# TensorE's transposes placed one by one among the products of a neighbouring layer, in both sweeps of an audio tower

### Which function is being tuned?

```python
h = blur_pool(x)                                # max of neighbours, 3-tap blur, stride 2: (8, 1500, 256)
h = h + attn(layernorm(h))
h = h + ffn(layernorm(h))

def attn(x):                                    # a test-time-trained memory of two layers
    keys, queries, values = x @ Wk, x @ Wq, x @ Wv
    alr = sigmoid(x @ Wlr + blr) * 0.1
    def lmm(Ws, bs, x):
        for i in range(2): x = x + silu(x @ Ws[i] + bs[i])
        return x
    # gradient of sum(alr * mean((lmm(Ws, bs, keys) - values)**2)) over all tokens, for Ws and bs
    nWs, nbs = adamw_step(Ws, gWs), adamw_step(bs, gbs)
    return lmm(nWs, nbs, queries)

def ffn(x):                                     # eight experts of three layers, mixed by a softmax gate
    w = softmax(mean(x, axis=0) @ Wr + br)
    h = relu(bn(einsum('bfd,edh->bfeh', x, W1) + b1))
    h = relu(bn(einsum('bfeh,ehk->bfek', h, W2) + b2))
    y = einsum('bfeh,ehd->bfed', h, Wo) + bo
    return einsum('bfed,fe->bfd', y, w)
```

### What was edited?

In the first sweep `layer` takes a function `turn` and issues one transpose behind each half k of each product: those of dz1 stand in the layer k, those of x1 in the layer dx, those of xn in the layer z1. A group's first transpose carries the waits that stood before the group, its last one the semaphore; the fourth stands behind the layer's last product. In the second sweep the two transposes of the second norm stand in the first half (m = 0) of the second expert layer, and those of q1 in the first half of the first expert layer. The layer's own semaphore is still raised by its last product. The other engines' programs are unchanged.

```diff
-                def product(dst, left, right, start=True, stop=True):
+                def product(dst, left, right, stop=True, turn=None):
                     n = 0
                     for k in range(KT):
                         for h, g in ((HI, HI), (HI, LO), (LO, HI)):
                             n += 1
-                            last = mm(dst, left(h, k), right(g, k), start=start and n == 1,
+                            last = mm(dst, left(h, k), right(g, k), start=n == 1,
                                       stop=stop and n == 3 * KT, skip_group_check=True)
+                        if turn is not None:
+                            turn(k)
                     return last
...
-                def layer(dst, turned_in, w, l=None):
+                def layer(dst, turned_in, w, filled, l=None, turn=None):
                     for a in range(2):
                         out = dst[0:TOK, a * D:(a + 1) * D]
                         last = product(out, lambda h, k: turned_in[:, a, h, k, :], lambda h, k: w[:, h, k, :],
-                                       stop=l is None)
+                                       stop=l is None,
+                                       turn=None if turn is None else lambda k: turn(a, k) if (a, k) != (1, 1) else None)
                         if l is not None:
                             last = mm(out, bias_on[:, :], bias[:, l, :], start=False, stop=True, skip_group_check=True)
-                    return last
+                    last.then_inc(filled, 1)
+                    if turn is not None:
+                        turn(1, 1)
...
+                    def turn_xn(a, k):
+                        if (a, k) == (0, 0):
+                            pe.wait_ge(xn_ready, s.n(NORM))
+                        last = transpose(p_k, xn[:, s.slot(NORM, 3)], a, k)
+                        if (a, k) == (1, 1):
+                            last.then_inc(xt_filled, 1)
...
-                        layer(p_z0, xt, w_z, 0).then_inc(z0_filled, 1)
-                        layer(p_k, xt, w_k).then_inc(k_filled, 1)
-                    if s.has(BACK):
-                        pe.wait_ge(dz1_ready, s.n(BACK))
-                        transposes(p_z1, dz1).then_inc(dz1t_filled, 1)
+                        layer(p_z0, xt, w_z, z0_filled, l=0)
+                        layer(p_k, xt, w_k, k_filled, turn=turn_dz1 if s.has(BACK) else None)
...
-                        layer(p_dx, dz1_t, w_1t).then_inc(dx_filled, 1)
-                    if s.has(CUR):
-                        pe.wait_ge(x1_ready, s.n(CUR))
-                        pe.wait_ge(gates0_ready, s.n(CUR))
-                        transposes(p_z0, x1[:, s.slot(CUR, 2)]).then_inc(x1t_filled, 1)
+                        layer(p_dx, dz1_t, w_1t, dx_filled, turn=turn_x1 if s.has(CUR) else None)
...
-                        layer(p_z1, x1_t, w_1, 1).then_inc(z1_filled, 1)
-                    if s.has(NORM):
-                        pe.wait_ge(xn_ready, s.n(NORM))
-                        transposes(p_k, xn[:, s.slot(NORM, 3)]).then_inc(xt_filled, 1)
+                        layer(p_z1, x1_t, w_1, z1_filled, l=1, turn=turn_xn if s.has(NORM) else None)
...
# second sweep
-                    if not alone(s):
-                        normed_transposes(s)
...
-                        layer(s, 1, p_2, ffn_w[1], lambda h, k: h1s[:, h, k, :], l2_filled)
+                        layer(s, 1, p_2, ffn_w[1], lambda h, k: h1s[:, h, k, :], l2_filled,
+                              turn=(lambda k: turn_normed(s, k)) if turns_normed(s) else None)
...
-                        transposes(p_t, q1[:, b % 3, :]).then_inc(q1t_filled, 1)
...
                         layer(s, 0, p_1, ffn_w[0],
-                              lambda h, k: xt_use[:, h, k, at, :].rearrange("p b t -> p (b t)"), l1_filled)
+                              lambda h, k: xt_use[:, h, k, at, :].rearrange("p b t -> p (b t)"), l1_filled,
+                              turn=(lambda k: turn_q1(s, k)) if turns_q1 else None)
```

More of the change, by code:

```diff
@@ L807, in product, with transpose @@
                             n += 1
-                            last = mm(dst, left(h, k), right(g, k), start=start and n == 1,
+                            last = mm(dst, left(h, k), right(g, k), start=n == 1,
                                       stop=stop and n == 3 * KT, skip_group_check=True)
-                    return last
+                        if turn is not None:
+                            turn(k)
+                    return last
+                def transpose(dst, src, a, k):
+                    at = (a * KT + k) * TOK
+                    return nc.tensor.transpose(dst[:, at:at + TOK], src[:, a, k * 128:(k + 1) * 128],
+                                               eye[0:TOK, 0:TOK])
                 def transposes(dst, src):
@@ L815, in transposes @@
                         for k in range(KT):
-                            at = (a * KT + k) * TOK
-                            last = nc.tensor.transpose(dst[:, at:at + TOK], src[:, a, k * 128:(k + 1) * 128],
-                                                       eye[0:TOK, 0:TOK])
+                            last = transpose(dst, src, a, k)
                     return last
@@ L833, in layer, with turn_dz1, turn_x1 @@
                         last = product(out, lambda h, k: turned_in[:, a, h, k, :], lambda h, k: w[:, h, k, :],
-                                       stop=l is None)
+                                       stop=l is None,
+                                       turn=None if turn is None else lambda k: turn(a, k) if (a, k) != (1, 1) else None)
                         if l is not None:
                             last = mm(out, bias_on[:, :], bias[:, l, :], start=False, stop=True, skip_group_check=True)
-                    return last
+                    last.then_inc(filled, 1)
+                    if turn is not None:
+                        turn(1, 1)
                 def step(s):
                     first = isinstance(s.b, int) and s.b * PAIRS + s.t == BACK
+                    def turn_dz1(a, k):
+                        if (a, k) == (0, 0):
+                            pe.wait_ge(dz1_ready, s.n(BACK))
+                        last = transpose(p_z1, dz1, a, k)
+                        if (a, k) == (1, 1):
+                            last.then_inc(dz1t_filled, 1)
+                    def turn_x1(a, k):
+                        if (a, k) == (0, 0):
+                            pe.wait_ge(x1_ready, s.n(CUR))
+                            pe.wait_ge(gates0_ready, s.n(CUR))
+                        last = transpose(p_z0, x1[:, s.slot(CUR, 2)], a, k)
+                        if (a, k) == (1, 1):
+                            last.then_inc(x1t_filled, 1)
+                    def turn_xn(a, k):
+                        if (a, k) == (0, 0):
+                            pe.wait_ge(xn_ready, s.n(NORM))
+                        last = transpose(p_k, xn[:, s.slot(NORM, 3)], a, k)
+                        if (a, k) == (1, 1):
+                            last.then_inc(xt_filled, 1)
                     if s.has(CUR):
@@ L846, in step @@
                             pe.wait_ge(x1t_ready, s.n(CUR + 1))
-                        layer(p_z0, xt, w_z, 0).then_inc(z0_filled, 1)
-                        layer(p_k, xt, w_k).then_inc(k_filled, 1)
-                    if s.has(BACK):
-                        pe.wait_ge(dz1_ready, s.n(BACK))
-                        transposes(p_z1, dz1).then_inc(dz1t_filled, 1)
+                        layer(p_z0, xt, w_z, z0_filled, l=0)
+                        layer(p_k, xt, w_k, k_filled, turn=turn_dz1 if s.has(BACK) else None)
+                    elif s.has(BACK):
+                        for a in range(2):
+                            for k in range(KT):
+                                turn_dz1(a, k)
                     if s.has(CUR):
@@ L860, in step @@
                         pe.wait_ge(dz1t_ready, s.n(BACK))
-                        layer(p_dx, dz1_t, w_1t).then_inc(dx_filled, 1)
-                    if s.has(CUR):
-                        pe.wait_ge(x1_ready, s.n(CUR))
-                        pe.wait_ge(gates0_ready, s.n(CUR))
-                        transposes(p_z0, x1[:, s.slot(CUR, 2)]).then_inc(x1t_filled, 1)
+                        layer(p_dx, dz1_t, w_1t, dx_filled, turn=turn_x1 if s.has(CUR) else None)
+                    elif s.has(CUR):
+                        for a in range(2):
+                            for k in range(KT):
+                                turn_x1(a, k)
                     if s.has(BACK):
@@ L869, in step @@
                         pe.wait_ge(x1t_ready, s.n(CUR))
-                        layer(p_z1, x1_t, w_1, 1).then_inc(z1_filled, 1)
-                    if s.has(NORM):
-                        pe.wait_ge(xn_ready, s.n(NORM))
-                        transposes(p_k, xn[:, s.slot(NORM, 3)]).then_inc(xt_filled, 1)
```

(75 more changed lines are left out.)

### What did one profiled run look like?

One profiled execution on the slowest core, in us unless ns is written; L12 is line 12 of the kernel. 1 busy time (PEld: TensorE's weight loads), 2 busy tenths in 40 slices (PEclk: granted clock), 3 DMA queues, 4 the chain that ended last, 5 costly groups with the idle time before them and its releaser, 6 DMA issues.

```text
span 2634.6 us, 45685 instructions
## 1 busy us (share of the span) xinstructions
PE 2525.8 (96%) x15540; PEld 2260.1 (86%) x15540; DVE 1620.8 (62%) x3318; ACT 1602.5 (61%) x2806; POOL 742.5 (28%) x843
## 2 busy tenths in 40 slices
PE   2999999999569999999999999999999999999998
PEld 2999999999458888888888888888888888888887
DVE  3777777776656656565565656556565665656554
ACT  2666666666346656666665666666666666666665
POOL 5888888885340011011001101001011001101100
PEclk9999999999779999999999999999999999999999
DMA  3232322221330021111012111011211012111000
GB/s 125 98 112 107 112 103 100 98 92 57 106 100 25 24 63 32 54 42 39 27 33 64 32 49 46 9 58 32 64 32 44 21 33 63 32 55 34 24 9 9
DMA packets 82029, 148.85 MB, mean 56 GB/s; under 512 B 5327, under 2 KB 74802, under 8 KB 79794
## 3 DMA queue, kind: packets, MB, share of 16 engines
q1 hardware_dynamic: 81794, 145.97, 17.1%
HBM read 72.22 MB, written 49.15 MB: 46 GB/s over the span
## 4 chain that ended last, share of the span: by engine, by line
PE 71%; POOL 1%; issue 0%; DVE 0%; DMA 0%; SPq 0%; ACT 0%; ACTq 0%; DVEq 0%; POOLq 0%
PE p L1407 61%; PE p_z L1407 7%; PE p_t L1413 2%; PE p_z L1460 1%; POOL ffn_w L1178 0%; DMA acc<-in_L_ffn_W_dram 0%; PE p_z L1474 0%; POOL rstd L1161 0%; POOL feat L1172 0%; SPq L1127 0%; POOL var_eps L1156 0%; SPq L1088 0%; DVE ffn_w L1390 0%; PE p_z L1470 0%; DVE xn L1356 0%
## 5 line engine op out<-in xcount | busy, mean ns | idle before, releaser
L1407 PEld LDWEIGHTS p<-ffn_w,h2s 128*125 128x125 f32 x4608 | 580.2, 186 | 26.7 <-issue 5.2
L1407 PE MATMUL p<-ffn_w,h2s 128*125 128x256 f32 x4608 | 600.6, 283 | 2.2 <-DVE h2s L1284 2.2
L1407 PE MATMUL p<-h1s,ffn_w 128*128 128x500 f32 x2304 | 566.1, 394 | 1.6 <-DVE h1s L1284 1.6
L1407 PE MATMUL p<-xt_use,ffn_w 128*128 128x500 f32 x2304 | 560.7, 392 | 0.0
L1284 DVE TENSOR_TENSOR h2s<-h2f,h2s 128x500 fp32r<-128x500 f32 x384 | 261.1, 680 | 416.3 <-ACT h2s L1198 414.7
L1193 ACT ACTIVATE h2f<-p,bn_shift,bn_scale 128x500 f32<-128x500 f32 x384 | 295.2, 769 | 336.2 <-PE p L1407 336.2
L1407 PEld LDWEIGHTS p<-xt_use,ffn_w 128*128 128x128 f32 x2304 | 426.1, 188 | 80.7
L1407 PEld LDWEIGHTS p<-h1s,ffn_w 128*128 128x128 f32 x2304 | 420.2, 188 | 79.0 <-DVE h1s L1284 2.0
L1284 DVE TENSOR_TENSOR h1s<-h1f,h1s 128x500 fp32r<-128x500 f32 x384 | 261.0, 680 | 215.2 <-ACT h1s L1198 210.2
L1277 DVE SCALAR_TENSOR_TENSOR acc<-p,gate,acc 125x256 f32<-125x256 f32 x768 | 330.0, 475 | 93.2 <-PE p L1407 67.5
L1193 ACT ACTIVATE h1f<-p,bn_shift,bn_scale 128x500 f32<-128x500 f32 x384 | 295.5, 769 | 44.6 <-PE p L1407 44.6
(11 more groups left out here) (214 smaller groups left out, 3627.6 us busy)
## 6 DMA issues: line engine op xcount, KB each, us to landing
xt_dram<-x_t SPq DMA_DIRECT2D x48, 500.0 KB, 3.3
x_t<-xt_dram SPq DMA_DIRECT2D x96, 250.0 KB, 7.7
xt_use<-xt_new SPq DMA_DIRECT2D x24, 1000.0 KB, 10.1
h_dram<-hbuf SPq DMA_DIRECT2D x24, 500.0 KB
res<-h_dram SPq DMA_DIRECT2D x96, 125.0 KB
out_dram<-acc SPq DMA_DIRECT2D x24, 500.0 KB
rows<-in_x_dram SPq DMA_DIRECT2D x8, 1250.0 KB
rows<-in_x_dram SPq DMA_DIRECT2D x8, 1000.0 KB
```

The lines of the kernel that those rows point to most:

```text
L1407: last = mm(dst, left(h, k), right(g, k), start=start and n == 1, stop=stop and n == 3 * KT, skip_group_check=True)
```

### How fast was the old version?

| | value |
|---|---|
| median of 3 runs | 2636.44 us |
| the profiled execution's own time | 2636.39 us |
| its span | 2634.6 us |
| mean granted TensorE clock | 0.987 |
| PE busy | 2525.8 us, 96% (15540 matmuls) |
| PEld busy | 2260.1 us, 86% (15540 weight loads) |
| VectorE (DVE) busy | 1620.8 us, 62% |
| ScalarE (ACT) busy | 1602.5 us, 61% |
| GpSimd (POOL) busy | 742.5 us, 28% |
| PE on the chain that ended last | 71% of the span |

### Faster or slower?

The edit cost 0.75% of the run time.

The kernel after takes 2657.03 us (median of 4 runs, 2654.51 to 2657.32), the kernel before 2636.46 us beside it. The ratio is 1.0075 with a 95% interval of 1.0057 to 1.0092: slower by about 20.6 us. The profiled execution after has a span of 2655.5 us against 2634.6.

A forecast was written before the change was run, and what follows sets the result against it. The prediction took TensorE to bound both sweeps and summed 2636.4 + 15 (wait for x_t) + 1 to about 2652 us, 2630 to 2661 in 8 of 10, with chances of 0.22 faster, 0.10 within 0.2%, 0.68 slower.

The forecast's parts named there:

- the mechanism as forecast: First sweep: z1_filled comes 0.32 us later, so TensorE's wait for x_t grows by that in 48 steps, +15 us.
- A transpose placed singly: Both sweeps: a lone transpose costs TensorE the same 0.107 us as in a group, so gain about zero.
- The strongest way to the other side: Lone transposes cost 0.057 us, freeing about 49 us over both sweeps, less 15: 2602 us; chance of faster 0.22.
- The reason given: Both sweeps: a transpose waits for the next weight load, which 125 columns can't cover, hence 0.107 us each.
- The layers k and dx, said to have slack: First sweep: these layers' products end 0.32 us later, but readers of p_k and p_dx have that slack.
- Stalls for xn: First sweep: stalls of early waits for xn may add 1 or 2 us.
- For the second sweep: Second sweep: q1_t and xt_new come 1.4 us later, into slack, costing 0 to 2 us.

### Why was the prediction right, and what its sum left out?

The change was forecast to slow the kernel by 15 to 16 us, to 2652 us; it took 2657.03 us, 20.6 us over the kernel before.

**The main cause.** The four transposes of xn stand among the products of the layer z1, and three of them lie ahead of its last product. So `z1_filled` is raised three transposes later. ScalarE, which works in order, evicts z1 before it casts x_t, VectorE follows, and TensorE's next layer waits for x_t: 0.55 us a step where it was 0.23. Over the first sweep that wait grew from 21.3 to 36.4 us, by 15.1 of the 20.9 us that the span grew. With xn's transposes alone put back into a group the kernel took 2641.7 us, so 15.3 of the 20.6 us came back; with them alone placed singly and all else as before it took 2655.5 us, 18.7 us over its base (the profiled span grew by 16.5 us in the first sweep and by about 3 behind it). When ScalarE and VectorE were told to make x_t ahead of z1's eviction, single and grouped transposes of xn took the same time, 2646.6 us (the new order itself lost 10 us). That is the mechanism as forecast, and the size was 0.32 us a step forecast, 0.33 measured (steps of 13.06 us with this part alone, 12.735 before).

**A transpose placed singly costs nearly what it costs in a group.** Forecast as 0.107 us each, so no gain. It held to some 0.01 us for four of them: from z1's first weight load to the load behind the last transpose it is 2.17 us with a group and 2.18 with single ones, and in the second sweep the layer with its two transposes takes 2.84 and 2.83 us. The strongest way to the other side, that a single transpose would cost only the 0.057 us of its columns and free 49 us, did not happen. The reason given was that 125 columns can't cover the next product's weight load. It fits the spacing of 0.107 us, and products of only 8 columns in the second sweep stand 0.109 us apart too; but it was not shown for transposes, since turning 64 tokens in place of 125 also stopped the transpose's own load from overlapping, and lost 0.28 us each. The Trainium skill ("TensorE: Matmul & The Clock Gate", section "LDWEIGHTS (loading the stationary operand)") gives a load's time in ns as its columns over 1.2, by which an estimate for the 128 columns of a transpose's load is 107 ns. The trace's distance of 0.107 us between the loads of two transposes agrees with it; the row of one such load is 0.14 us long, as it overlaps the next.

**The layers k and dx, said to have slack, nearly had it.** Their readers also get the bank 0.32 us later. With dz1's and x1's transposes single and xn's in a group, a step is 12.77 us against 12.735: 0.04 us, about 2 us over the sweep, where nothing was forecast. By the medians of its weight loads the readers did have the slack, to within 0.01 us: TensorE's wait for dz_t is 0.25 us where it was 0.24. The layers k and dx with their transposes each take some 0.012 us longer by themselves, which is some 0.003 us for each transpose that is placed singly.

**Stalls for xn, forecast at 1 to 2 us, did not come.** In the step looked at, the load of xn's first transpose starts right behind the layer's third load, and the list of waits has none for these transposes but one of 13.9 us ahead of the first layer, as before. The term was wrong, though its size was covered by others.

**What the sum missed.** The step grew by 0.366 us in all (13.10 against 12.735), which is 16.9 us from the first group of dz1's transposes to the last. The rest of the first sweep's 19.0 us, 2.1 us, lies ahead of the first group. Some 1.6 of it come in the first full step, where TensorE's granted clock fell: from the start of the z0 layer to the fourth transpose of dz1 it is 5.04 us after and 3.48 before. The same stretch, 64 to 70 us, before and after (stretch, length, busy us of PE, PEld, DVE, ACT, POOL, then the granted clock, the DMA share and GB/s):

```profile
64.00:70.00 6.00, 5.78 (x47) 5.58 (x48) 5.13 (x11) 4.25 (x9) 3.81 (x3) 1.00 0.47 141
```

```profile
64.00:70.00 6.00, 5.24 (x31) 5.24 (x32) 3.79 (x7) 3.44 (x7) 3.24 (x2) 0.72 0.45 139
```

A mean of 0.72 is 1.2 GHz for a part of the stretch and 2.4 for the rest, and it got through 31 matmuls instead of 47. Ahead of it TensorE had waited 2.29 and 2.10 us with some 2 us of work between; before it had waited 2.29 and 1.78 and kept 2.4 GHz. The last 1.9 us lie behind the first sweep: from dz1's last transpose to the first one of q1, between the sweeps, it is 43.4 us against 42.0, and from there to the end 0.5 us more. With xn's transposes alone placed singly, and the second sweep as before, there are 2.5 and 0.5 us more, so the 1.9 us can't be put down to the second sweep's transposes. Its macros did grow, from 156.86 to 156.98 us between starts ten macros apart (156.81 to 156.85 in three runs with the second sweep as before), which is 1.2 us in ten macros, and the rest of the sweep gave part of it back. For the second sweep 0 to 2 us were forecast.

### What carries over to other kernels?

Work put among the products of a layer delays that layer's own completion by all of it that lies ahead of the last product (here 0.33 us for three transposes), even if the group as a whole ends at the same time. Before moving it, follow both semaphores, the group's and the host layer's, to the first engine that handles both in order: there the later one sets the time. And look at the spacing of weight loads, not at the matmuls' durations, before counting on neighbours to hide a short matmul.

### What did the runs show of the hardware that was not expected?

- A transpose of 64 tokens (64 rows of the array) among products of 128 rows cost 0.28 us more than one of 125 rows, in a run that shortened 160 of the second sweep's. Its weight load did not start until PEld had been idle for 0.36 us, while that of 125 rows overlapped the product ahead of it.
- In the fill of the first sweep TensorE's granted clock fell to a mean of 0.72 over 6 us when a second wait grew from 1.78 to 2.10 us. With xn's transposes alone placed singly it was 0.72 as well, with 2.11 us. The kernel with xn's transposes back in a group shows 0.67 there with a second wait of 1.77 us (and 0.76 in the 6 us ahead of it), so the length of the wait alone does not decide it.
